# Ten norms over the feature axis in a chain of transformer blocks: centring by one product, inverses spread from a broadcast column

### What is the reference?

```python
def _layernorm(x, axis=-1, eps=1e-05):
    m = jnp.mean(x, axis=axis, keepdims=True)
    v = jnp.var(x, axis=axis, keepdims=True)
    return (x - m) / jnp.sqrt(v + eps)
def layer_normalize(p):                      # twice inside _L1_attn_ref
    mean = jnp.mean(p, axis=-1, keepdims=True)
    st_dev = jnp.sqrt(jnp.mean((p - mean) ** 2, axis=-1, keepdims=True))
    return (p - mean) / st_dev
def _rmsnorm(x, w):                          # twice inside _L1_ffn_ref: on its input, on its second half
    rms = jax.lax.rsqrt(jnp.mean(x * x, axis=-1, keepdims=True) + EPS)
    return w * (x * rms)
...
x = x + 0.5 * _L0_ffn_ref(_layernorm(x, axis=-1), ...)    # f1: mixture of 8 experts and a shared one
x = x + _L0_attn_ref(_layernorm(x, axis=-1), ...)         # a1: causal attention
x = x + 0.5 * _L0_ffn_ref(_layernorm(x, axis=-1), ...)    # f2
x = x + 0.5 * _L1_ffn_ref(_layernorm(x, axis=-1), ...)    # g1: window attention and 32 experts
x = x + _L1_attn_ref(_layernorm(x, axis=-1), ...)         # b1: encoder block
x = x + 0.5 * _L1_ffn_ref(_layernorm(x, axis=-1), ...)    # g2
```

### Which lines change?

Three things change in `feature_norm`. Centring is one product with I - 1/D (`centre_w`, made once at the start on GpSimd); ScalarE squares its result from PSUM, and VectorE copies it to SBUF behind that. The inverses are spread without a diagonal: the column of inverses, broadcast along the free axis, is the stationary operand of a product with the identity, one for each 128 tokens. In a double norm both roots are taken from one variance v, of v + eps and of v (1 + eps) + eps^2, and both spreads lie in one PSUM tile. The addition behind b1j goes by chunks. The order of the products and the semaphores follow from that; the constants of eps are set once instead of in every norm. Apart from the norms, the encoder's attention no longer loads and converts the causal mask that it doesn't use.

The diff, without its blank lines and cut behind the norm:

```diff
@@ -197,13 +197,17 @@
         def _(pool):
             pool.memset(sbuf["zero_bf"][:], 0.0).then_inc(zeroed, 1)
             pool.memset(sbuf["mean_w"][:], 1.0 / D).then_inc(zeroed, 1)
-            pool.wait_ge(zeroed, 2)
+            for column, value in enumerate((EPS, EPS ** 2, 0.0)):
+                pool.memset(sbuf["eps"][:, column:column + 1], value).then_inc(zeroed, 1)
+            pool.wait_ge(loaded, 16 * len(names))
+            pool.wait_ge(zeroed, 5)
+            pool.tensor_tensor(sbuf["centre_w"][:], sbuf["ident"][:], sbuf["mean_w"][:], ALU.subtract
+                               ).then_inc(zeroed, 1)
+            pool.wait_ge(zeroed, 6)
 def feature_norm(nc, tag, sbuf, src, dst, width, eps, center=True, weight=None, second=None,
                  early=None, split=None, prepare=None, add_to=None):
@@ -212,30 +216,22 @@
     per_chunk = max(1, width // (4 * 128))
     C = per_chunk * 128
     nch = width // C
+    kinds = 1 if second is None else 2
     with Phase(nc, tag) as p:
-        mean = [p.ps(f"mean{s}") for s in range(2)] if center else None
+        centered = [p.ps(f"centered{n}", [128, C]) for n in range(nch)] if center else None
         power = [p.ps(f"power{s}", [128, per_chunk]) for s in range(2)]
-        spread = [p.ps(f"spread{n}") for n in range(nch)]
+        spread = [p.ps(f"spread{s}", [128, kinds, C]) for s in range(2)]
         square = p.sb("square", [128, width])
-        diagonal = p.sb("diagonal", [128, width])
         nt = width // 128
-        dev, inv = p.sb("dev", [128, nt]), p.sb("inv", [128, nt])
-        if second is not None:
-            diagonal2 = p.sb("diagonal2", [128, width])
-            power_sb, inv2, dev2 = p.sb("power_sb", [128, nt]), p.sb("inv2", [128, nt]), p.sb("dev2", [128, nt])
-            spread2 = mean + spread[0:2]
-        eps_col = p.sb("eps_col", [128, 2])
-        mean_done, centered, squared = p.sem("mean_done"), p.sem("centered"), p.sem("squared")
-        power_done, dev_done, inv_done = p.sem("power_done"), p.sem("dev_done"), p.sem("inv_done")
-        eps_set, scaled, spread_done = p.sem("eps_set"), p.sem("scaled"), p.sem("spread_done")
-        primed = p.sem("primed")
-        diagonals = [p.sem(f"diagonals{s}") for s in range(2)]
-        column, dev2_done, inv2_done, scaled2 = (p.sem("column"), p.sem("dev2_done"), p.sem("inv2_done"),
-                                                 p.sem("scaled2"))
-        spread2_done, added = p.sem("spread2_done"), p.sem("added")
-        diagonals2 = [p.sem(f"diagonals2{s}") for s in range(2)]
+        dev, inv = p.sb("dev", [128, nt, kinds]), p.sb("inv", [128, nt, kinds])
+        primer = p.sb("primer", [128, 1])
+        centre_done, squared, power_done = p.sem("centre_done"), p.sem("squared"), p.sem("power_done")
+        dev_done, inv_done, spread_done = p.sem("dev_done"), p.sem("inv_done"), p.sem("spread_done")
+        scaled, added, primed, kept = p.sem("scaled"), p.sem("added"), p.sem("primed"), p.sem("kept")
+        scaled2 = p.sem("scaled2")
         block = p.block()
-        x = dst if center else src
+        held = dst if center else src
         @block.sync
         def _(sp):
@@ -244,25 +240,9 @@
             if split is not None:
                 split.load(sp, split.STAGES)
-        def lay(engine, n, columns, into, done):
-            engine.tensor_tensor(
-                into[:, chunk(n, C)].rearrange("p (t c) -> p t c", c=128),
-                sbuf["ident"][:].unsqueeze(1).to_broadcast([128, per_chunk, 128]),
-                columns[:, chunk(n, per_chunk)].unsqueeze(2).to_broadcast([128, per_chunk, 128]),
-                ALU.mult).then_inc(done[n % 2], 1)
         @block.gpsimd
         def _(pool):
-            pool.memset(eps_col[:], eps / D ** 2).then_inc(eps_set, 1)
-            for n in range(1, nch, 2):
-                pool.wait_ge(inv_done, n + 1)
-                lay(pool, n, inv, diagonal, diagonals)
-            for n in range(1, nch if second is not None else 0, 2):
-                pool.wait_ge(inv2_done, 1)
-                lay(pool, n, inv2, diagonal2, diagonals2)
             if prepare is not None:
-                pool.wait_ge(diagonals[1], nch // 2)
                 prepare(pool)
         @block.tensor
@@ -270,148 +250,124 @@
             def keep_busy(products):
                 for _ in range(products):
-                    pe.matmul(spread[nch - 1][:, 0:128], sbuf["mean_w"][:], sbuf["ident"][:],
+                    pe.matmul(spread[1][:, 0, 0:128], sbuf["mean_w"][:], sbuf["ident"][:],
                               start=True, stop=True)
-            def average(n):
-                if n >= 2:
-                    pe.wait_ge(centered, n - 1)
-                pe.matmul(mean[n % 2][:, 0:C], sbuf["mean_w"][:], src[:, chunk(n, C)], start=True,
-                          stop=True).then_inc(mean_done, 1)
+            def centre(n):
+                pe.matmul(centered[n][:], sbuf["centre_w"][:], src[:, chunk(n, C)], start=True,
+                          stop=True).then_inc(centre_done, 1)
             def powers(n):
                 pe.wait_ge(squared, n + 1)
                 if n >= 2:
                     pe.wait_ge(dev_done, n - 1)
-                    if second is not None:
-                        pe.wait_ge(column, n - 1)
                 for t in range(per_chunk):
                     mm = pe.matmul(power[n % 2][:, t:t + 1], square[:, chunk(n * per_chunk + t, 128)],
                                    sbuf["mean_w"][:, 0:1], start=True, stop=True)
                 mm.then_inc(power_done, 1)
             def widen(n):
-                pe.wait_ge(diagonals[n % 2], n // 2 + 1)
-                pe.matmul(spread[n][:, 0:C], sbuf["mean_w"][:], diagonal[:, chunk(n, C)], start=True,
-                          stop=True).then_inc(spread_done, 1)
+                pe.wait_ge(inv_done, n + 1)
+                if n >= 2:
+                    pe.wait_ge(scaled, n - 1)
+                for kind in range(kinds):
+                    for t in range(per_chunk):
+                        column = inv[:, n * per_chunk + t, kind:kind + 1]
+                        mm = pe.matmul(spread[n % 2][:, kind, chunk(t, 128)], column.to_broadcast([128, 128]),
+                                       sbuf["ident"][:], start=True, stop=True, skip_group_check=True)
+                mm.then_inc(spread_done, 1)
             if center:
-                average(0)
-                average(1)
+                centre(0)
+                centre(1)
                 keep_busy(4)
             else:
                 keep_busy(9)
             for n in range(nch):
-                if n == nch - 1:
-                    widen(0)
                 powers(n)
                 if center and n + 2 < nch:
-                    average(n + 2)
-            for n in range(1, nch):
-                widen(n)
-            for n in range(nch if second is not None else 0):
-                pe.wait_ge(diagonals2[n % 2], n // 2 + 1)
-                if n >= 2:
-                    pe.wait_ge(scaled, n - 1)
-                else:
-                    pe.wait_ge(centered, nch)
-                pe.matmul(spread2[n][:, 0:C], sbuf["mean_w"][:], diagonal2[:, chunk(n, C)], start=True,
-                          stop=True).then_inc(spread2_done, 1)
+                    centre(n + 2)
+                if n >= 1:
+                    widen(n - 1)
+            widen(nch - 1)
         @block.scalar
         def _(act):
             def squares(n):
                 if center:
-                    act.wait_ge(centered, n + 1)
-                act.activation(square[:, chunk(n, C)], x[:, chunk(n, C)], ACT.Square).then_inc(squared, 1)
+                    act.wait_ge(centre_done, n + 1)
+                act.activation(square[:, chunk(n, C)], centered[n][:] if center else src[:, chunk(n, C)],
+                               ACT.Square).then_inc(squared, 1)
             def deviations(n):
+                tiles = chunk(n, per_chunk)
                 act.wait_ge(power_done, n + 1)
-                act.activation(dev[:, chunk(n, per_chunk)], power[n % 2][:], ACT.Sqrt,
-                               bias=eps_col[:, 0:1], scale=1.0 / D ** 2).then_inc(dev_done, 1)
-            act.wait_ge(eps_set, 1)
-            act.activation(dev[:, 0:1], sbuf["mean_w"][:, 0:1], ACT.Sqrt, bias=eps_col[:, 0:1]
+                for kind in range(kinds):
+                    mm = act.activation(dev[:, tiles, kind], power[n % 2][:], ACT.Sqrt,
+                                        bias=sbuf["eps"][:, kind if eps else 2:kind + 1 if eps else 3],
+                                        scale=1.0 + eps * kind)
+                mm.then_inc(dev_done, 1)
+            act.activation(primer[:], sbuf["mean_w"][:, 0:1], ACT.Sqrt, bias=sbuf["eps"][:, 0:1]
                            ).then_inc(primed, 1)
             squares(0)
             squares(1)
-            act.wait_ge(primed, 1)
             for n in range(nch):
                 deviations(n)
```

(113 more changed lines are left out.)

### What did one profiled run look like?

How to read it: one execution, slowest core, us unless ns; L and a number is a source line. 1 busy time by engine, 2 the same in 40 slices (tenths; PEclk the granted TensorE clock), 3 DMA queues, 4 the chain that set the end, 5 groups by cost and what they waited for, 6 DMA issues and landing times. The chain is left out here.

```text
span 848.9 us, 11433 instructions; the slowest of 8 cores (837.2 to 848.9 us)
## 1 busy us (share of the span) xinstructions
PE 691.2 (81%) x3619; PEld 443.0 (52%) x3619; DVE 531.6 (63%) x1182; ACT 354.4 (42%) x737; POOL 209.6 (25%) x261
## 2 busy tenths in 40 slices
PE   7799986599989689775697899819899977668798
PEld 4677763233333478562354798502244265634787
DVE  2399975398860248575982688549885123657277
ACT  2255543006557145313473355440255712146265
POOL 1456512001112013278800454101000000600033
PEclk9899996589999789985899899869999975779899
DMA  4322002310100022314401444223210001210042
GB/s 99 121 105 89 24 13 67 79 41 4 44 2 1 1 63 50 128 37 131 125 6 42 107 120 120 63 53 65 65 48 1 20 0 67 61 39 1 3 123 83
DMA packets 39411, 49.05 MB, mean 58 GB/s; under 512 B 13487, under 2 KB 30063, under 8 KB 38967
## 3 DMA queue, kind: packets, MB, share of 16 engines
q1 hardware_dynamic: 38257, 47.14, 19.9%
q10 hardware_dynamic: 1094, 1.18, 0.5%
HBM read 44.28 MB, written 2.45 MB: 55 GB/s over the span
## 5 line engine op out<-in xcount | busy, mean ns | idle before, releaser
L1893 DVE TENSOR_REDUCE a1x_maxima<-a1x_bank 128x1 f32<-128x512 f32 (+3 forms) x128 | 68.8, 584 | 25.3 <-PE a1x_bank L1743 18.3
L1929 ACT ACTIVATE a1x_probs<-a1x_e_bank 128x1024 f32<-128x1024 f32 (+3 forms) x64 | 52.0, 865 | 69.7 <-PE a1x_e_bank L1815 69.2
L1893 DVE TENSOR_REDUCE b1x_maxima<-b1x_bank 128x1 f32<-128x512 f32 x96 | 60.0, 682 | 18.7 <-PE b1x_bank L1743 18.3
L1929 ACT ACTIVATE b1x_probs<-b1x_e_bank 128x1024 f32<-128x1024 f32 x48 | 46.4, 1022 | 49.5 <-PE b1x_e_bank L1815 49.4
L1743 PE MATMUL a1x_bank<-a1a_k_slot,a1a_q_slot 72*128 72x512 bf16 (+3 forms) x128 | 45.4, 377 | 1.6 <-DVE a1x_maxima L1893 1.3
L1705 POOL TENSOR_SCALAR_AFFINE_SELECT a1x_probs<-a1x_probs 128x256 f32<-128x256 f32 x32 | 12.9, 406 | 110.4 <-ACT a1x_probs L1929 109.9
L702 ACT ACTIVATE f1e_high<-f1e_hidden 128x512 fp32r<-128x512 f32 x36 | 22.8, 633 | 37.9 <-DVE f1e_hidden L722 37.8
L1743 PE MATMUL b1x_bank<-b1a_k_slot,b1a_q_slot 72*128 72x512 bf16 x96 | 37.4, 403 | 0.0
L1741 PE MATMUL b1x_bank<-zero_bf 128*128 128x512 bf16 x52 | 22.3, 429 | 17.5 <-DMA b1a_q_slot<-scratch_enc_q_parts 17.2
L335 ACT ACT_TABLE_LOAD x8 | 10.3, 1283 | 60.6 <-PEq L59 60.6
L1815 PE MATMUL a1x_e_bank<-a1a_q_slot,a1a_k_slot 75*128 75x512 bf16 (+3 forms) x128 | 32.0, 340 | 2.1 <-ACT a1x_probs L1929 1.8
(11 more groups left out here) (596 smaller groups left out, 1901.9 us busy)
## 6 DMA issues: line engine op xcount, KB each, us to landing
g_w_raw<-in_win_experts SPq DMA_DIRECT2D x32, 192.0 KB, 2.4
g1e_share<-scratch_combine SPq DMA_DIRECT2D x32, 192.0 KB, 4.0
f1e_share<-scratch_combine SPq DMA_DIRECT2D x9, 512.0 KB, 4.2
g2e_share<-scratch_combine SPq DMA_DIRECT2D x32, 128.0 KB, 2.9
f_w_raw<-in_moe_w SPq DMA_DIRECT2D x9, 384.0 KB, 4.0
a1a_k_slot<-scratch_causal_k_parts SPq DMA_DIRECT2D x12, 192.0 KB
f2e_share<-scratch_combine SPq DMA_DIRECT2D x9, 256.0 KB, 4.3
b1x_window<-scratch_bias_table SPq DMA_DIRECT2D x6, 320.0 KB, 3.9
```

The lines of the kernel that those rows point to most:

```text
L1893: dve.tensor_reduce(maxima[:, k0 // NC, col:col + 1], from_bank[:, 0:width], AX, ALU.max).then_inc(taken, 1)
L1929: act.activation(probs[u % 2][:, 2 * pair:2 * pair + 2, 0:width], e_bank[pair][:, :, 0:width], ACT.Exp, scale=scale).then_inc(exp_done, 1)
```

### How long did it take before?

| | before |
|---|---|
| time, median of 3 runs | 850.2 us (848.19 to 853.56) |
| the profiled execution, its own time | 850.64 us |
| its span (slowest core, core 5) | 848.9 us |
| spans of the 8 cores | 837.2 to 848.9 us |
| PE busy | 691.2 us, 81% |
| VectorE (DVE) busy | 531.6 us, 63% |
| ScalarE (ACT) busy | 354.4 us, 42% |
| GpSimd (POOL) busy | 209.6 us, 25% |
| first start of the squares in f1n, a1n, f2n, g1n, g1o | 10.9, 125.0, 290.9, 353.6, 461.7 us |
| the same in b1n, b1f, b1j, g2n, g2o | 539.5, 698.3, 709.5, 718.4, 791.7 us |
| granted TensorE clock, mean of core 5 | 0.887 |

### What was predicted before the run?

Norms between serial stages were taken as bound by a chain of short steps between engines. Gains 4.2 + 2.8 + 8.8 less 1.8 make 14.0 us, so 850.2 becomes 836.2 us; forecast 836, between 829 and 843.

### Did it help?

The edit saved 2.5% of the run time.

| | before | after |
|---|---|---|
| time, median of 4 runs each | 851.9 us (848.2 to 854.6) | 829.6 us (826.7 to 831.7) |
| ratio | | 0.975, interval [0.972, 0.978] |
| the profiled execution, its own time | 850.64 us | 826.67 us |
| its span (slowest core) | 848.9 us | 825.0 us |
| spans of the 8 cores | 837.2 to 848.9 us | 813.8 to 825.0 us |

The account below looks back on a forecast made before the run.

Parts of the forecast that it names:

- The double norm g1n gains 4.2 us, capped at 4.4 by the loads of the next stage: End of g1n: both roots from one variance remove most of 5.1 us; next stage's last load, landing at 359.8, caps it.
- g2n gains 2.8 us: Double norm g2n, with three chunks and the same loads as g1n: estimated gain 2.8 us.
- The eight single norms gain 1.1 us each, 8.8 in all: Single norms: the square's 0.75 us wait for the subtraction and GpSimd's 0.40 us diagonal both vanish; 8.8 us in all.
- 1.8 us are lost, 0.5 at the start and 1.3 by more products in the wide norms: Costs: centring matrix's subtraction after the loads, about 0.5 us; more and shorter products in wide norms, about 1.3 us.
- The other side, a stall by loads of the zero-step column: PE's queue in every norm: column loads stall PE, norms lose the saved gap and 0.2 us more, giving 852 us.

### Why was the prediction right, and where it fell short?

**The main cause of the measured outcome** is that the inverses are spread without a diagonal. With the diagonals put back alone the norms grew by 10.4 us of the 18.5 by which they had become shorter; with the diagonals removed alone from the kernel before, they shrank by 8.7 us, and the kernel took 841.5 us, 0.988 of the time before (0.975 and 0.969 with all parts). The mean of the first norm, f1n, varies by 2 us with the clock that the cores have at the start of an execution; without it the two numbers are 9.0 and 8.7 of 17.9 us. The single variance for both roots is worth 3.1 us of the norms (3.6 without f1n) and the product in place of the subtraction 2.6 (1.6), each by what came back when it alone was undone; 2.4 us (3.8) belong to no single part. The diagonals' share of the whole kernel is less sure than that of the norms: with them put back it took 0.994 of the time before, but about 7 us of that stood in the stages between the norms, and it is not shown why.

The forecast was 836 us, range 829 to 843, a gain of 14.0 us; measured were 829.6 us as the median and a ratio of 0.975, which is 21 us. The direction held, and the time lies at the lower edge of the range; a second set of runs of the same kernel had its median at 826.9 us, below it.

- *The double norm g1n gains 4.2 us, capped at 4.4 by the loads of the next stage.* The size came out, in part by luck. The next stage starts 4.2 us earlier on the mean of the cores (3.9 in a second execution), the norm itself is 4.9 us shorter, and on core 7 VectorE now waits 2.3 us for the last load. But the load lands at another time on each core, so the gain was 2.9 to 4.9 us, and four of the eight cores passed the cap of 4.4, which had been worked out for one core. The norm's second half, from 357.81 to 363.16 us, was 5.35 us long, not 5.1. And the forecast gave its end to the single variance; with the second inverse serial again only 2.2 of the 4.9 us came back, with the diagonals again 1.6, with the subtraction again 0.5.
- *g2n gains 2.8 us.* 3.2 were measured.
- *The eight single norms gain 1.1 us each, 8.8 in all.* 11.2 us were measured, and this term was mis-sized. The gains were 0.4 us in f1n (1.2 on cores with the high clock all through), 3.0 in a1n, 1.9 in f2n, 0.7 in g1o, 0.9 in b1n, 1.0 in b1f, 1.4 in b1j and 1.8 in g2o. The forecast took what it read in f2n for all eight, though g1o and g2o have no subtraction at all, and in the norms of three chunks the last diagonal is VectorE's and not GpSimd's. It put the square's wait of 0.75 us down to the subtraction and gave the diagonal only its 0.40 us at the last column. With the subtraction put back alone the wait is 0.41 us; with the diagonals removed alone, from the kernel before, it is 0.41 us as well and the single norms gain 7.3. In the kernel before, the diagonal cost twice: as a step of the chain, and in VectorE's queue ahead of the next subtraction. And 1.4 us came at a1n from a fill on GpSimd that had stood behind the last diagonal; the forecast didn't look at what else was in that queue. It also left out the clock inside the norms, which in f2n rose from 0.80 to 1.00. Why g2o gained 1.8 us is open: 0.9 came with the diagonals removed alone.
- *1.8 us are lost, 0.5 at the start and 1.3 by more products in the wide norms.* The first product came 0.5 to 1.0 us later, but in the kernel before without diagonals, which has no matrix for centring, it came 0.6 us later too; so it is not shown that the matrix costs this. Its subtraction takes 0.45 us on GpSimd. The other part isn't seen: a1n, with its chunks of 256 tokens, is 1.5 us shorter from its first product to its last write. f1n, as wide, gains only 0.4 and 0.8 us on the mean of the cores, but there the clock differs; on cores where all its weights load at the high clock's speed it took 8.6 us before and 7.4 after, 1.2 us less. The forecast named no row for this loss.
- *The stages between the norms keep their time.* The forecast's sum had no term for them, and they took 5.7 and 3.5 us less in two executions. Only 0.7 us of this is shown to come from the change: the feed-forward behind the norm b1f took 5.2 us at a granted clock of 0.51 before, 4.5 at 0.65 after, and 5.2 at 0.51 when the norms of the changed kernel were stretched by 16.9 us with nothing but squares on ScalarE; between these, the longer b1f, the lower its clock. For the rest scatter is a rival that stands. With the norms stretched the stages took 743.6 us (744.2 before), but with the second inverse serial again they took 743.9, with norms only 3 us longer, and with the diagonals again 746.8. The causal attention, 153.8 us at 0.869 before, 152.0 and 151.3 at 0.887 and 0.891 after, went to 153.2 at 0.877 with stretched norms, but to 152.3 at about the same clock with the second inverse serial, which leaves the norm ahead of it as it is. The causal mask that the encoder's attention no longer loads is no cause: the stage that holds this attention took 150.8 us before and 150.8 and 151.0 after.
- *The other side, a stall by loads of the zero-step column,* didn't come: two passes load in 0.30 us, as from a full tile.

In g1n, where PE used to wait for the column work behind the fourth chunk, the granted clock over norm and handover was 0.675 before and 0.965 after (means of the cores; the levels are 1.2 and 2.4 GHz, so 0.675 is a third of the time at full and the rest at half speed). The Trainium skill, "TensorE: Matmul & The Clock Gate", Part 1, The HAM clock gate, says that the clock is granted by PE's activity and that an idle PE has 1.2 GHz. The trace agrees in the feed-forward, where lengthening the norms alone brought the low clock back (0.51).

### What carries over to other kernels?

A column of factors that has to be spread over the partitions needs no diagonal: broadcast along the free axis it can be the stationary operand of a product with the identity, and one step between two engines goes from every chunk. In a chain of short steps, count for an instruction not only its own time but also what stands behind it in its engine's queue, and in the queue of the engine that waits for it. When such a chain gets shorter, look at what was hidden behind it (here a load that now ends last, and a fill that no longer does).

### Not expected of the hardware

Making the norms longer, with PE idle in them, slowed down a short stage behind one of them: 5.2 instead of 4.5 us for two products of 384 columns and their additions, with a clock of 0.51 instead of 0.65. A square of 128x256 elements read from PSUM took 0.38 us on ScalarE, one read from SBUF 0.41 (0.27 and 0.30 for 128x128). And the length of the first norm, the first work after the loads, differs between cores of one execution from 7.4 to 12.9 us. On the core with 12.9 us its weight loads took the time of the low clock (0.55 us for two passes, where 0.30 is the time at the high one), although the profile counts that stretch at a granted clock of 1.00: its first clock record on this core stands at 34.7 us, so before it the loads tell the clock and the record doesn't.
